# Row tiles of a graph kernel fetched by SyncE and ScalarE in all six edge passes, at their place in the order of edges

**Profile.** How to read it: one execution, slowest core, us unless ns; L and a number is a source line. 1 busy time by engine, 2 the same in 40 slices (tenths; PEclk the granted TensorE clock), 3 DMA queues, 4 the chain that set the end, 5 groups by cost and what they waited for, 6 DMA issues and landing times. The chain is left out here.

```text
span 13462.1 us, 284832 instructions
## 1 busy us (share of the span) xinstructions
PE 9326.4 (69%) x42980; PEld 6098.0 (45%) x42981; DVE 6104.6 (45%) x22010; ACT 1501.4 (11%) x3204; POOL 9490.0 (70%) x9933
## 2 busy tenths in 40 slices
PE   6888888888888877777775555556666665555555
PEld 5666665566666554545452222224444444222222
DVE  4333333455555456666663333334444443333334
ACT  1000002344444310000010000001000001000000
POOL 5777774677777447777756777775777775777776
PEclk6555555677777655555555555555555556555555
DMA  4333331122222111111111111111222221111111
GB/s 99 86 85 85 86 86 46 43 52 52 52 52 51 33 28 40 39 40 39 39 34 28 29 29 29 29 29 54 56 56 56 56 56 41 29 29 29 29 29 34
DMA packets 667509, 637.35 MB, mean 47 GB/s; under 512 B 393521, under 2 KB 408881, under 8 KB 666050
## 3 DMA queue, kind: packets, MB, share of 16 engines
q0 software_dynamic: 314400, 375.36, 14.7%
q1 hardware_dynamic: 332394, 248.64, 6.6%
q10 hardware_dynamic: 19512, 3.36, 0.1%
HBM read 540.79 MB, written 80.67 MB: 46 GB/s over the span
## 5 line engine op out<-in xcount | busy, mean ns | idle before, releaser
L1160 PE MATMUL PS<-arena 128*64 128x128 f32 (+3 forms) x28282 | 6252.9, 387 | 3551.7 <-DMA arena<-table,idxw 1099.5
L1160 PEld LDWEIGHTS PS<-arena 128*64 128x64 f32 (+3 forms) x28282 | 3967.4, 202 | 5648.1 <-issue 2726.6
L252 POOL DMA_INDIRECT arena<-table,idxw x4992 | 4738.7, 949 | 1675.0 <-issue 1400.9
L231 POOL DMA_INDIRECT arena<-table,idxw x4833 | 4633.6, 959 | 1526.5 <-issue 1311.2
L301 DVE TENSOR_TENSOR agg<-PS,agg 64x128 f32 (+2 forms) x9825 | 2809.7, 286 | 5365.3 <-PE PS L1160 4928.7
L292 DVE TENSOR_SCALAR arena<-W,rel 128x128 f32<-128x128 f32 x8177 | 2197.1, 284 | 29.2 <-issue 19.2
L1160 PE MATMUL PS<-W,arena 17*128 17x64 f32 (+6 forms) x5092 | 1068.7, 394 | 90.1 <-ACT arena L633 39.8
L1160 PEld LDWEIGHTS PS<-W,arena 17*128 17x128 f32 (+3 forms) x5092 | 1015.2, 301 | 179.5 <-issue 119.6
L695 ACT ACTIVATE arena<-PS 128x320 bf16<-128x320 f32 x1672 | 731.5, 438 | 1280.6 <-PE PS L1256 1274.3
L1079 DVE TENSOR_TENSOR_SCAN arena<-arena,PS 64x512 f32<-64x512 bf16 x416 | 528.8, 1271 | 588.2 <-PE PS L1343 586.4
L633 ACT ACTIVATE arena<-agg 64x896 f32 (+5 forms) x70 | 65.9, 941 | 6164.8 <-PEq L361 4077.3
(11 more groups left out here) (101 smaller groups left out, 2334.9 us busy)
## 6 DMA issues: line engine op xcount, KB each, us to landing
arena<-table,idxw POOLq DMA_INDIRECT x9825
arena<-table ACTq DMA_DIRECT2D x6400, 0.2 KB
arena<-table SPq DMA_DIRECT2D x6400, 0.2 KB
arena<-ea_in SPq DMA_DIRECT2D x208, 256.0 KB, 3.0
edge_term<-arena SPq DMA_DIRECT2D x208, 256.0 KB
arena<-edge_term SPq DMA_DIRECT2D x208, 256.0 KB
arena<-table ACTq DMA_DIRECT2D x3200, 0.5 KB
arena<-table SPq DMA_DIRECT2D x3200, 0.5 KB
```

Source lines behind the costliest of these rows:

```text
L231: pool.indirect_dma_start(out=ps.msg[:, j, :], out_offset=None, in_=table[ps.k], in_offset=bass.IndirectOffsetOnAxis(ap=idxw[:, j:j + 1], ...
L252: pool.indirect_dma_start(out=ps.msg[:, j, :], out_offset=None, in_=table[ps.k], in_offset=bass.IndirectOffsetOnAxis(ap=idxw[:, j:j + 1], ...
L1160: return pe.matmul(out_, lhsT, rhs, start=start, stop=stop)
```

**Timings so far.**

| | before |
|---|---|
| median of 3 runs | 13481.2 us |
| profiled execution, its span | 13463.91 us, 13462.1 us |
| POOL busy in the span | 9490.0 us (70%), 9825 gathers |
| PE, DVE, ACT busy | 9326.4, 6104.6, 1501.4 us |
| granted TensorE clock, mean | 0.558 |
| index load, issue to landing, L0 | 1.7 us |
| `ea_in` load, time of its issue on SyncE, L0 | 0.36 us |
| index loads on SyncE from 8000 to 8500 us (L3a) | 49 |
| matmul pair of one tile, L3a | 0.66 us |

**Computes.**

```python
# L0: msg = h[src] + (edge_attr_64 @ We + b);  agg = segment_sum(msg, dst)
# L1: msg = relu([h[dst], h[src], edge_attr_16] @ W_m1 + b) @ W_m2 + b;  segment_sum(msg, dst)
# L2: e = theta(h)[src] + (phi(h) - theta(h))[dst];  out = segment_max(e, dst)
# L3, three times (64, 128 and 64 wide gathers):
def _mean_agg(h, src, dst, deg):
    summed = jax.ops.segment_sum(h[src], dst, num_segments=N_NODES)
    return summed / deg[:, None]
```

**Patch.** Row tiles are now tiles 15 of certain iterations, and GpSimd leaves them out. In L0 and the SAGE passes it is every second iteration (a turn of 4 iterations has two), with 64 rows from SyncE and 64 from ScalarE; in L1 and L2 every fourth (a turn of 8 has two), with all 128 rows from SyncE. They are summed in the same order and PSUM slots as all other tiles, and the separate row sums and the shortened last iteration are gone. SyncE does one chunk of 16 rows, then waits until half an iteration is used, then loads indices and the pass's own operand. In all passes it now waits on tiles used or summed, where L0 to L2 waited on tiles gathered. In L0 ScalarE loads the edge features and stores the edge terms.

```diff
+ROW_TILES = NT // (2 * U)
...
+            def __init__(self, k, name, rows, turn):
+                self.k, self.rows, self.width, self.turn = k, rows, widths[k], turn
+                self.turns = NIT // turn
+                self.row_h = {(turn // 2 - 1, U - 1): 0, (turn - 1, U - 1): 1}
...
+            [("l0", P, 4), ("l1", D + 1, 8), ("l2", D, 8), ("l3a", D, 4), ("l3b", H, 4), ("l3c", D, 4)]))
...
+        def pool_gathers(pool, ps, used, unit):
+            n, c = U // unit, 4 // unit
+            with pool.Fori(0, ps.turns) as q:
+                for ii in range(ps.turn):
+                    it = At(q, ii, ps.turn)
+                    for g in range(4):
+                        pool.wait_ge(used, it.n(n, (g + 1) * c))
+                        if g % 2 == 0:
+                            pool.wait_ge(ps.idx_ready[g // 2], it.n(16, 16))
+                        hold(pool)
+                        for j in range(4 * g, 4 * g + 4):
+                            if (ii, j) in ps.row_h:
+                                continue
+                            pool.indirect_dma_start(
...
+            def fetch(self, q, h, c, last=False):
+                eng, ps = self.eng, self.ps
+                if c == 0:
+                    eng.wait_ge(row_idx_in[self.who][h], q * 16 + (self.before[h] + 1) * 16)
+                    hold(eng)
+                _, rows = nc.values_load_multi_w_load_instructions(
+                    self.at[:, h, c * 16:c * 16 + 16], engines=[row_engine[self.who]], min_val=0, max_val=ROWS - 1,
...
+                for p, r in zip(self.mine[c * 16:c * 16 + 16], rows):
+                    eng.dma_start(ps.row_msg[p:p + 1, h, :], table[ps.k][bass.ds(r, 1), :]
+                                  ).then_inc(ps.rows_landed[h], 16)
+                if c == self.chunks - 1 and not last:
+                    self.numbers_in(q + 1, h)
...
+            def halves_in(ps, used, per, more_in, rows):
+                def turn(q, last=False):
+                    for ii in range(ps.turn):
+                        it, nxt = At(q, ii, ps.turn), At(q, ii + 1, ps.turn)
+                        for h in range(2):
+                            place = ii * 2 + h
+                            rows.fetch(q, place // rows.chunks, place % rows.chunks, last)
+                            if last and ii == ps.turn - 1:
+                                continue
+                            sp.wait_ge(used, it.n(U // per, U // per + (h + 1) * HALF // per))
+                            hold(sp)
+                            idx_in(sp, ps, nxt, h)
+                            more_in(nxt, h)
...
-            with sp.Fori(1, NIT) as i:
-                next_idx(sp, PL0, i - 1, 0)
-                attributes_in(i, 0)
-                terms_out(i - 1, 1)
-                next_idx(sp, PL0, i - 1, 1)
-                attributes_in(i, 1)
-                terms_out(i, 0)
+            halves_in(PL0, PL0.summed, 1, attributes_in, rows)
...
+            def store_terms(it, h, last):
+                act.wait_ge(ew_mm, it.n(2, h + 1))
+                act.wait_ge(ew_stored[h], it.n(16, 16))
                 act.activation(ews[:, h, :], bank(4 + h), ACT.Copy).then_inc(ew_sb, 1)
+                if not last:
+                    features_in(At(it.q, it.ii + 1, it.turn), h)
+                act.wait_ge(ew_sb, it.n(2, h + 3))
+                act.dma_start(ew_dram[bass.ds(it.n(2 * P, h * P), P), :], ews[:, h, :]).then_inc(ew_stored[h], 16)
+            def turn0(rows, q, last=False):
+                for ii in range(PL0.turn):
+                    it = At(q, ii, PL0.turn)
+                    for h in range(2):
+                        place = ii * 2 + h
+                        store_terms(it, h, last and ii == PL0.turn - 1)
+                        if place % rows.chunks == 0:
+                            row_place_free(PL0, q, place // rows.chunks)
+                        rows.fetch(q, place // rows.chunks, place % rows.chunks, last)
...
-                regular(FULL, range(TAIL))
-                row_sum(QUADS - 1, 1)
+                with pe.Fori(0, ps.turns) as q:
+                    for ii in range(ps.turn):
+                        it = At(q, ii, ps.turn)
+                        sum_tiles(ps, it, range(U), lambda j: message(ps, it, j),
+                                  waits=lambda j: tile_landed(pe, ps, it, j))
```

**Outcome.** Run time went up by 2.0%.

The change makes the kernel slower: 13741.7 us (13736.5 to 13755.5, 4 runs) against 13473.3 us before, a ratio of 1.0205 with a 95% interval of 1.0178 to 1.0231. The profiled execution has a span of 13734.7 us, 272.6 us more than before.

| pass | gathers before, after | before, us | after, us | difference |
|---|---|---|---|---|
| L0 | 1664, 1612 | 2099.2 | 2306.5 | +207.3 |
| L1 | 1664, 1638 | 2119.9 | 2170.8 | +50.9 |
| L2 | 1664, 1638 | 2091.3 | 2103.7 | +12.4 |
| L3a, 64 wide | 1611, 1612 | 2045.4 | 2032.2 | -13.2 |
| L3b, 128 wide | 1611, 1612 | 2010.7 | 2038.7 | +28.0 |

What follows compares the result with a forecast made beforehand. The prediction took SyncE's issue and its waits on row tiles to bound the kernel instead of GpSimd's gathers. The passes summed to +110 or +490 us; +280 was taken between them, giving 13760 us, range 13400 to 14000.

Steps and rivals of the forecast that it cites:

- SyncE's part: All passes: SyncE has little room; in passes one to three its 9.8 to 10.1 us per half exceed GpSimd's 9.7 to 9.8.
- GpSimd sets the pace, and 104 gathers fewer are worth 130 us at most: All six passes: gathers leave about every 1.25 us; 104 fewer give 130 us back if nothing else binds.
- SyncE has no room for a chunk of 16 rows every half iteration beside its other loads: SyncE's half iteration: 9.2 or 9.5 us in SAGE passes, 9.8 to 10.1 us in passes one to three.
- the forecast's 9.5 us per half: SAGE pass, SyncE: 500 us less 34.7 us of waits, over 49 halves.
- its 9.2 us: SAGE pass, SyncE's half: 8.87 us from index load to last row, about 0.3 us more to the next load.
- The last chunk of a row tile stands ahead of SyncE's wait for that tile, 2.4 us per row tile: SyncE's loop: a landing (1.7 us) and a matmul pair (0.7 us) are added per row tile.
- the first pass, forecast at 2163 to 2226 us: Pass one: SyncE also issues edge terms or mask, some 0.6 us; 2163 or 2226 us against 2077 before.
- The three SAGE passes at 2038 to 2101 us, bound by SyncE: SAGE passes: 52 x (4 x 9.2 or 9.5 + 2.4) us each, against 2046, 2010, 2046 before.
- Second and third pass at 2116 to 2179 us: Passes two and three: 26 x (8 x 9.8 or 10.1 + 3) us, against about 2127 and 2093 before.
- The strongest case against: All passes: SyncE's row issue is elastic, GpSimd stays the bound, 104 gathers come back whole, 13350 us; faster given 0.23.

**Why the prediction was right.**

The forecast was 13760 us, slower by 2%, and 13741.7 us was measured. The direction and SyncE's part were understood; that the total came so close was luck, as terms that were wrong by up to 143 us offset one another. The main cause of the outcome is the first pass: fetching its row tiles (tiles whose rows come by one small DMA each from SyncE and ScalarE, and not by a gather on GpSimd) cost it 207 us (2099.2 to 2306.5). The last 16 rows of each row tile were issued just ahead of a wait, on the same engine, for work behind that very tile. With the same loads on ScalarE issued half an iteration earlier the pass fell by 135.0 us to 2171.5; with SyncE's earlier too it took 2152.6 in one kernel and 2105.6 in another; without rows 2090.8.

- **GpSimd sets the pace, and 104 gathers fewer are worth 130 us at most: right for the first pass.** Before, gathers left every 1.248 us there in 700 to 1500 us (the forecast took 2077 us from this for a pass that took 2099.2). None of the gain was seen in the change, as GpSimd stopped being the bound there. With half the rows in the first pass and their loads early, 26 gathers fewer made it 27 us shorter than before (2072.0 us).
- **SyncE has no room for a chunk of 16 rows every half iteration beside its other loads: right, but the time per half was put together otherwise.** The forecast was 9.8 to 10.1 us per half in the first pass. With both engines' loads early SyncE showed no wait at all in 500 us and took 82.4/8 = 10.3 us per half in one kernel, 80.1/8 = 10.0 in another, where GpSimd's gathers need 9.7. In the change itself most halves with neither a row tile's end nor the gap told next took 9.3 to 9.7 us. The rest is a gap about 3 us longer than the others, once per loop body, which the forecast did not name; the kernel before had it in its 64 wide SAGE pass (4.39 us from an index load's end to the next rows, elsewhere 1.6 to 1.7), and the forecast's 9.5 us per half there, a mean over 500 us, contained it where its 9.2 us did not. The kernel before has no instruction packets on the DMA queues in 1000 to 1500 us of the first pass; the kernel after has 60, 0.49 MB, and with no rows in that pass there are none again. The Trainium skill, "Runtime: NRT & Kernel Launch", section "Instruction fetch mechanics", says that a taken branch to a target outside the current window of instructions must wait for its page to be fetched. That agrees with a gap once per body; no run here changed the body's size alone.
- **The last chunk of a row tile stands ahead of SyncE's wait for that tile, 2.4 us per row tile: the mechanism was right, the size in the first pass was not.** With ScalarE's loads early SyncE took 2.40 us from its last row to the next index load, about 0.3 us where it had no such wait; in the change as it is, 5.4 us (1248.76 to 1254.14). The step that failed is that ScalarE's half of the rows was left out. In the first pass its chunk goes out after its ACTIVATE, which copies the products of TensorE's matmuls on the edge features out of PSUM, and TensorE does these matmuls only after the row tile. ScalarE's last row went out at 1252.30, the tile's matmuls began at 1253.28, and the next ACTIVATE came at 1257.69, 14.61 us after the last one in place of 9.3 to 9.8. So the first pass, forecast at 2163 to 2226 us, took 2306.5.
- **The three SAGE passes at 2038 to 2101 us, bound by SyncE: too long, and for the 64 wide ones the bound was wrong.** They took 2032.2, 2038.7 and 2032.9 us; kernels with the same code in these passes took 2031.7 to 2050.7, about the forecast's lower end. In 500 us of the first of them GpSimd waited 0.6 us for indices and SyncE 19.8 us for tiles, so GpSimd still set the pace. SyncE's plain half iteration there takes 8.8 to 9.4 us, and a row tile adds about 1.7 us (2.03 us from its last row to the next index load, about 0.3 elsewhere) and not 2.4. In the 128 wide pass GpSimd did wait for indices, 10.2 us in 500; with SyncE's chunks early that was 1.8 us and the pass 2013.6, about its 2010.7 before.
- **Second and third pass at 2116 to 2179 us: the second (2170.8) came out inside for another reason.** With no rows there, and all 1664 gathers, it still took 2175.6 us, so the rows are not what it lost by. SyncE, with no rows to fetch, waited 691.5 of 800 us for messages to be used, and loaded the indices behind this wait and not ahead of it as before the change. GpSimd, which waited for no indices there before the change, waited 33.4 us for them. TensorE's matmuls also cost 3% more per tile, at a granted clock of 0.72 instead of 0.75. The old wait was not put back alone, so the late index loads are the likely cause and not a tested one, and what made the clock fall is open. The third took 2103.7 us, below the forecast, 2068.1 with SyncE's chunks early and 2088.5 without rows: there the loop on SyncE was the cause of the loss.

So the total was met because a first pass forecast 80 to 143 us too short and SAGE passes and a third pass forecast too long offset one another. The strongest case against, that SyncE keeps up and 13350 us result, did not come true even with the order mended in every pass: that took 13517.8 us, beside 13510.6 us for the kernel before in the same measurement (ratio 1.0007, 0.9990 to 1.0024). The remedy for the first pass's wait is the one that the Trainium skill gives in "DMA: Bandwidth & Descriptors", section "Rules for kernel authors": issue a DMA early, do other work, and wait for it late. The measured numbers agree, 135.0 us for moving ScalarE's issue alone.

**What to carry to other kernels.**

When work moves from a full engine to emptier ones, write down for each of them everything it does in one period, and then what each waits for right after its last new instruction. If that wait is for the work just issued, or for anything queued behind it in another engine's order, latency is added to every period, and issuing one period earlier takes it away without saving a single instruction. Then compare the new engine's period with the pace of the engine relieved: here 16 rows per half iteration filled SyncE, and half as many, issued early, let GpSimd set the pace again.

**What the runs showed of the hardware.**

- A row load of 256 bytes with an address from a register costs SyncE and ScalarE 0.40 to 0.43 us of issue (6.33 to 6.86 us for 16). Between the end of the previous load's issue and the first of 16 lie mostly another 1.4 to 1.8 us, in which the 16 registers are loaded. The rows of 512 bytes in the 128 wide pass cost the same (6.40 and 6.39 us for 16).
- The row issued last had landed and its matmul begun 0.98 us after its issue ended (1252.30 to 1253.28), less than the 1.7 us from issue to landing of a 4 KB index load.
- A loop body with many unrolled row loads shows a gap of about 3 us once per body on both SyncE and ScalarE. In the run with all chunks early, SyncE's next rows begin 4.7 to 4.8 us after `ea_in`'s end and not 1.4 to 1.8, and ScalarE's next ACTIVATE 2.7 us after its last row (1244.35 to 1247.03) and not 0.1 to 0.5.
- The first pass took 2152.6 and 2105.6 us in two kernels that differ only in later passes, so a difference of 2% in a pass bound by SyncE's issue is not evidence of a cause by itself. In passes that GpSimd paces it was less: the first SAGE pass took 2032.2 to 2050.7 us in six kernels with the same code there.
